# Mixture of experts: the up bias as a 97th row of the product, and one Gelu for three blocks

## The chip, the cores and the metric

The kernel runs on one core of a Trainium2 chip. The metric is the device time of one execution in microseconds (us); less is better. TensorE is called PE below (PEld is its weight loading), VectorE DVE, ScalarE ACT, GpSimd POOL and SyncE SP, as the profile does. SP computes nothing here: its instruction stream issues the DMA transfers. SPq in a row of the trace is that stream.

## The reference

The program is a small model: an image stage, a text stage, attention, a router, and a layer of experts. The change lies in the last one. Cut to what matters, the reference computes there, for 3648 tokens of 192 values, 8 experts with 768 hidden values and 2 experts for each token:

```python
h = einsum('th,efh->etf', xf, Wi) + bi[:, None, :]        # up product and up bias
h = gelu(h)
expert_out = einsum('etf,ehf->eth', h, Wo) + bo[:, None, :]
out = sum over the 2 chosen experts of weight * expert_out
```

## The kernel before

The stages run one after the other; the expert stage is the last. The router has written the rows of the tokens, sorted by expert, to the DRAM tensor `dispatch`, and a table `slots` in SBUF that says for each of 64 slots of 128 rows: where its rows begin, which expert it belongs to, and whether that expert differs from the one of two slots before (`changed`). An expert has about 8 slots in a row. Weights have two buffers, one for even and one for odd slots, so an expert's weights are loaded twice, once for its first slot and once for its second; in the other slots the DMA is issued with the condition `changed` false, moves nothing, and only counts up its semaphore.

For one slot `s` the work is this. PE turns the 128 rows (`turn`, two halves of 96 values, line 2050), DVE copies the turned halves to `xT` (line 2121), PE makes the up product (`up`, line 2062): six blocks of 128 hidden values, each of two products with 96 rows of contraction, in two groups of three blocks (one PSUM bank each). ACT applies Gelu block by block, with the up bias as its per-partition bias operand (line 2109, six instructions a slot). PE makes the down product out of the six blocks (`down_of`, line 2073), DVE adds the down bias (line 2130) and multiplies by the routing weight (line 2136), and POOL adds the 128 result rows to `out` with an indirect DMA (line 2036).

PE's order is written out by hand: up of slot `s`, turn of slot `s + 1`, down of slot `s - 1`. So the down product of a slot stands behind the up product of the next.

All loads of weights and rows are issued by SP, in program order. In each slot SP does `load(s)`: `load_up(s + 1)`, `load_down(s)`, `load_rows(s + 4)`. `load_up` and `load_down` each load two registers out of `slots` first (`weights_of`, lines 1983 and 1984). Then `load_up` waits until the up product of the slot two before is done (`up_done`, lines 1990 and 1991) and until its six Gelus are done (`hidden_ready`, lines 1992 and 1993), since `up_b` is read by the Gelus. Then it issues the load of 96 x 1536 weights (line 1994) and that of the bias, 128 partitions of 6 values (line 1997). Both count up one semaphore, `up_loaded`; PE's `up` waits for 32 counts, that is, for both. `load_down` waits until the down bias of the slot two before was added (line 2004) and issues line 2005; `load_rows` issues line 1980. Each engine runs slots 0 to 7 and 56 to 63 as written out code with constants, and the slots between in a loop of 8 slots a turn, where the values waited for are worked out in registers. For SP it is `load(8)` to `load(55)` that stand in the loop, so the up loads of slots 9 to 56.

Of the kernel before, what the change touches and what calls it, by code (L numbers as in the profile page):

```python
# [1912 lines left out]
def expert_stage(nc, io, slots, wait_carrier):  # L1913
# [7 lines left out]
    with ExitStack() as ctx:  # L1921
# [6 lines left out]
        def sem(name):  # L1928
            return ctx.enter_context(nc.semaphore("moe_" + name))

        ident = sb("ident", [128, 128])
        up_w = sb("up_w", [HALF, 2, 2, F])
        up_b = sb("up_b", [128, 2, FB])
        down = sb("down", [128, 2, (FB + 1) * D])
        x = sb("x", [SLOT, AHEAD, ROW])
        xT = sb("xT", [HALF, 2, 2, SLOT])
        hidden = sb("hidden", [128, 2, FB, SLOT])
        biased = sb("biased", [SLOT, 2, D])
        result = sb("result", [SLOT, 2, D])
# [2 lines left out]
        down_ps = ps("down_ps", [SLOT, 2, 512])  # L1942

        ident_loaded = sem("ident_loaded")
        rows_loaded = [sem("rows_loaded_%d" % i) for i in range(AHEAD)]
        up_loaded = [sem("up_loaded_even"), sem("up_loaded_odd")]
        down_loaded = [sem("down_loaded_even"), sem("down_loaded_odd")]
# [23 lines left out]
        @block.sync  # L1971
        def _(sp):
            sp.dma_start(ident[:], io["ident"]).then_inc(ident_loaded, 16)

            def load_rows(s, i):
                row = sp.value_load(slots[0:1, 0, bass.ds(s, 1)], min_val=0, max_val=SPARE)  # L1976
                if reached(s, AHEAD):
                    sp.wait_ge(added, (s - (AHEAD - 1)) * 16)  # L1978
                    sp.sem_inc(wait_carrier, 1)
                sp.dma_start(x[:, i, :], io["dispatch"][bass.ds(row, SLOT), :]).then_inc(rows_loaded[i], 16)  # L1980

            def weights_of(s):
                expert = sp.value_load(slots[0:1, 1, bass.ds(s, 1)], min_val=0, max_val=EXPERTS - 1)  # L1983
                changed = sp.value_load(slots[0:1, 2, bass.ds(s, 1)], min_val=0, max_val=1)  # L1984
                return bass.ds(expert, 1), changed

            def load_up(s, par):
                expert, changed = weights_of(s)
                if reached(s, 2):
                    sp.wait_ge(up_done, (s - 1) * 2)  # L1990
                    sp.sem_inc(wait_carrier, 1)
                    sp.wait_ge(hidden_ready, (s - 1) * FB)
                    sp.sem_inc(wait_carrier, 1)
                sp.dma_start(up_w[:, par].rearrange("p h f -> p (h f)"),  # L1994
                             io["up_w"][expert].rearrange("e p f -> p (e f)"), cond=changed
                             ).then_inc(up_loaded[par], 16)
                sp.dma_start(up_b[:, par], io["up_b"][expert].rearrange("e p f -> p (e f)"), cond=changed  # L1997
                             ).then_inc(up_loaded[par], 16)

            def load_down(s, par):  # L2000
                expert, changed = weights_of(s)
                if reached(s, 2):
                    sp.wait_ge(bias_added, s - 1)
                    sp.sem_inc(wait_carrier, 1)
                sp.dma_start(down[:, par], io["down_w"][expert].rearrange("e p f -> p (e f)"), cond=changed  # L2005
                             ).then_inc(down_loaded[par], 16)

            def load(s, i):

                if not (isinstance(s, int) and s + 1 >= SLOTS):  # L2010
                    load_up(s + 1, (i + 1) % 2)
                load_down(s, i % 2)
                if not (isinstance(s, int) and s + LEAD >= SLOTS):
                    load_rows(s + LEAD, (i + LEAD) % AHEAD)

            load_rows(0, 0)
            load_up(0, 0)
            for s in range(1, LEAD):
                load_rows(s, s)
            for i in range(AHEAD):  # L2020
                load(i, i)
            with sp.Fori(1, ROUNDS - 1) as k:
                for i in range(AHEAD):
                    load(k * AHEAD + i, i)
            for i in range(AHEAD):
                load(SLOTS - AHEAD + i, i)
# [15 lines left out]
        @block.tensor  # L2042
        def _(pe):
            def turn(s, i, k):

                pe.wait_ge(rows_loaded[i], (k + 1) * 16)
                if reached(s, 2):
                    pe.wait_ge(xT_ready, s - 1)
                for h in range(2):
                    last = pe.transpose(turned_ps[:, i % 2, h * SLOT:(h + 1) * SLOT],  # L2050
                                        x[:, i, h * HALF:(h + 1) * HALF], ident[:])
                last.then_inc(turned, 1)

            def up(s, i, k):
                pe.wait_ge(up_loaded[i % 2], use_of_pair(i, k) * 32)
                pe.wait_ge(xT_ready, s + 1)
                for b in range(2):
                    if reached(s, 2):
                        pe.wait_ge(hidden_ready, (s - 2) * FB + (b + 1) * HB)
                    for m in range(b * HB, (b + 1) * HB):  # L2060
                        for h in range(2):
                            mm = pe.matmul(up_ps[:, (i % 2) * 2 + b, (m - b * HB) * SLOT:(m - b * HB + 1) * SLOT],  # L2062
                                           up_w[:, i % 2, h, m * 128:(m + 1) * 128], xT[:, i % 2, h, :],
                                           start=(h == 0), stop=(h == 1))
                    mm.then_inc(up_done, 1)

            def down_of(s, i, k):
                pe.wait_ge(down_loaded[i % 2], use_of_pair(i, k) * 16)
                pe.wait_ge(hidden_ready, (s + 1) * FB)
                if reached(s, 2):  # L2070
                    pe.wait_ge(bias_added, s - 1)
                for m in range(FB):
                    mm = pe.matmul(down_ps[:, i % 2, 0:D], hidden[:, i % 2, m, :],  # L2073
                                   down[:, i % 2, m * D:(m + 1) * D], start=(m == 0), stop=(m == FB - 1))
                mm.then_inc(down_done, 1)

            def step(s, i, k):

                up(s, i, k)
                if i + 1 < AHEAD:  # L2080
                    turn(s + 1, i + 1, k)
                elif not (isinstance(s, int) and s + 1 == SLOTS):
                    turn(s + 1, 0, k + 1)
                if i > 0:
                    down_of(s - 1, i - 1, k)
                elif reached(s, 1):
                    down_of(s - 1, AHEAD - 1, k - 1)

            pe.wait_ge(ident_loaded, 16)
            turn(0, 0, 0)  # L2090
            for i in range(AHEAD):
                step(i, i, 0)
            with pe.Fori(1, ROUNDS - 1) as k:
                for i in range(AHEAD):
                    step(k * AHEAD + i, i, k)
            for i in range(AHEAD):
                step(SLOTS - AHEAD + i, i, ROUNDS - 1)
            down_of(SLOTS - 1, AHEAD - 1, ROUNDS - 1)

        @block.scalar  # L2100
        def _(act):
            def gelu(s, i, k):
                act.wait_ge(up_loaded[i % 2], use_of_pair(i, k) * 32)
                if reached(s, 2):
                    act.wait_ge(down_done, s - 1)
                for m in range(FB):
                    if m % HB == 0:
                        act.wait_ge(up_done, s * 2 + (m // HB + 1))
                    act.activation(hidden[:, i % 2, m, :],  # L2109
                                   up_ps[:, (i % 2) * 2 + m // HB, (m % HB) * SLOT:(m % HB + 1) * SLOT], ACT.Gelu,  # L2110
                                   bias=up_b[:, i % 2, m:m + 1]).then_inc(hidden_ready, 1)

            over_slots(act, gelu)

        @block.vector
        def _(dve):
            def take_turned(s, i, k):
                dve.wait_ge(turned, s + 1)
                if reached(s, 2):
                    dve.wait_ge(up_done, (s - 1) * 2)  # L2120
                dve.tensor_copy(xT[:, i % 2], turned_ps[:, i % 2, 0:2 * SLOT].rearrange("p (h n) -> p h n", h=2)  # L2121
                                ).then_inc(xT_ready, 1)

            def weigh(s, i, k):
# [14 lines left out]
            def step(s, i, k):  # L2139
# [6 lines left out]
                elif reached(s, 1):  # L2146
                    weigh(s - 1, AHEAD - 1, k - 1)

            take_turned(0, 0, 0)
            for i in range(AHEAD):  # L2150
                step(i, i, 0)
# [27 lines left out]
def _layouts(a):  # L2179
# [99 lines left out]
    out["up_w"] = a["L0_ffn_Wi"].reshape(EXPERTS, F, 2, HALF).transpose(0, 3, 2, 1).reshape(EXPERTS, HALF, 2 * F)  # L2279
    down_w = a["L0_ffn_Wo"].reshape(EXPERTS, D, F // P, P).transpose(0, 3, 2, 1).reshape(EXPERTS, P, -1)  # L2280
    down_b = np.broadcast_to(a["L0_ffn_bo"][:, None, :], (EXPERTS, P, D))
    out["up_b"] = a["L0_ffn_bi"].reshape(EXPERTS, F // P, P).transpose(0, 2, 1)
    out["down_w"] = np.concatenate([down_w, down_b], 2)

    out["earlier"] = np.stack([np.triu(np.ones((PAIR, PAIR)), 1), np.ones((PAIR, PAIR))], 1).astype(np.float32)
# [25 lines left out]
```

## Time and profile before

| | us |
|---|---|
| median of 3 runs | 2215.55 (2213.97 to 2225.15) |
| the profiled execution, its own time | 2217.09 |
| its span, first to last instruction | 2215.3 |
| the expert stage in it, first load to the end | 1827 to 2215 |

The profile is of one execution. All stretches and pieces below are us from the start of its span. Its own time is 1.8 us over its span and 1.5 us over the median of the runs.

### The profile page before, as it was taken

What the parts mean: (1) busy time and instruction counts of PE and PEld (TensorE: products, weight loads), DVE (VectorE), ACT (ScalarE), POOL (GpSimd) and SP (SyncE); (2) the same over time, 40 slices, a digit from 0 to 9 for tenths busy, and PEclk for the clock granted to TensorE, in tenths of its full rate; (3) what the DMA queues carried; (4) which work ended last, traced back from release to release, by engine and by line L of the source; (5) the groups of instructions that cost most, each with busy time, mean ns of one, the idle gap of its engine ahead of it and who ended that gap; (6) DMA issues with size and microseconds to landing.
All of it is one profiled execution on the core that took longest, in us unless ns stands there. A gap on an engine that the chain in (4) does not pass through costs nothing. (4 is left out here: it accounts for less than half of the span.)

```text
span 2215.3 us, 41341 instructions
## 1 busy us (share of the span) xinstructions
PE 1925.1 (87%) x14658; PEld 1496.8 (68%) x14658; DVE 1082.3 (49%) x1979; ACT 930.4 (42%) x1794; POOL 407.7 (18%) x405
## 2 busy tenths in 40 slices
PE   8999989569999994689999999999997618888888
PEld 4666555324454452478888888888886618888888
DVE  6999885056666664344444444444443421111111
ACT  2565654322222220555556555656651303223222
POOL 1000000030100000012221222121221661223223
PEclk9999999879999996689999999999998559989999
DMA  5687867410000002322222222222221125342432
GB/s 136 174 205 200 212 170 186 118 47 14 7 14 6 20 1 58 107 70 62 69 66 72 66 62 67 63 68 69 70 59 41 52 71 130 82 123 46 113 82 30
DMA packets 143009, 182.91 MB, mean 83 GB/s; under 512 B 15933, under 2 KB 114369, under 8 KB 140339
## 3 DMA queue, kind: packets, MB, share of 16 engines
q1 hardware_dynamic: 127766, 167.58, 27.8%
q0 software_dynamic: 15104, 13.58, 3.9%
q8 instruction: 75, 1.23, 0.2%
q14 instruction: 64, 0.52, 0.1%
HBM read 172.49 MB, written 63.08 MB: 106 GB/s over the span
## 5 line engine op out<-in xcount | busy, mean ns | idle before, releaser
L1608 DVE SCALAR_TENSOR_TENSOR img_sb_acc<-img_sb_y,img_sb_par,img_sb_acc 128x3456 f32<-128x3456 f32 x80 | 305.5, 3819 | 2.8
L2062 PE MATMUL moe_ps_up_ps<-moe_sb_xT,moe_sb_up_w 96*128 96x128 f32 x1536 | 200.2, 292 | 40.3 <-DMA moe_sb_up_b<-in_up_b 39.4
L2062 PEld LDWEIGHTS moe_ps_up_ps<-moe_sb_xT,moe_sb_up_w 96*128 96x128 f32 x1536 | 194.4, 206 | 46.7 <-issue 41.5
L2109 ACT ACTIVATE moe_sb_hidden<-moe_ps_up_ps,moe_sb_up_b 128x128 f32<-128x128 f32 x384 | 113.0, 365 | 250.6 <-PE moe_ps_up_ps L2062 250.5
L730 POOL TENSOR_TENSOR att_sb_v_rows<-att_sb_v_rows,att_sb_v_b 114x768 f32<-114x768 f32 x64 | 116.7, 1823 | 510.9 <-DMA att_sb_v_rows<-v_dram 510.9
L902 ACT ACTIVATE att_sb_big<-att_ps_ring_ps,att_sb_qk_b 128x228 f32<-128x228 f32 x256 | 168.5, 693 | 93.1 <-PE att_ps_ring_ps L781 92.8
L781 PE MATMUL att_ps_ring_ps<-att_sb_xnT_high,att_sb_qkv_w_high 128*128 128x228 f32 x768 | 196.6, 280 | 0.0
L781 PE MATMUL att_ps_ring_ps<-att_sb_xnT_high,att_sb_qkv_w_low 128*128 128x228 f32 x768 | 177.5, 314 | 16.3 <-ACT att_sb_big L902 7.0
L255 PE MATMUL txt_ps_ring_ps<-txt_sb_xnT,txt_sb_in_w 96*96 96x512 f32 x384 | 179.2, 614 | 11.0 <-DVE txt_sb_conv L383 9.0
L1362 PE MATMUL img_ps_ring<-img_sb_x,img_sb_w 45*64 45x288 f32 x1920 | 148.0, 463 | 12.8 <-DMA img_sb_sb<-in_img_sb 6.5
L2036 POOL DMA_INDIRECT out_dram<-moe_sb_result,moe_sb_x x64 | 98.9, 1545 | 289.0 <-DVE moe_sb_result L2136 198.9
L781 PEld LDWEIGHTS att_ps_ring_ps<-att_sb_xnT_high,att_sb_qkv_w_high 128*128 128x128 f32 x768 | 151.8, 198 | 0.0
L255 PEld LDWEIGHTS txt_ps_ring_ps<-txt_sb_xnT,txt_sb_in_w 96*96 96x96 f32 x384 | 62.2, 168 | 124.9 <-issue 87.7
L781 PEld LDWEIGHTS att_ps_ring_ps<-att_sb_xnT_high,att_sb_qkv_w_low 128*128 128x128 f32 x768 | 120.9, 196 | 34.5 <-ACT att_sb_big L902 15.1
L2121 DVE COPY moe_sb_xT<-moe_ps_turned_ps 96x256 f32<-96x256 f32 x64 | 26.9, 421 | 231.0 <-PE moe_ps_turned_ps L2050 231.0
L2073 PE MATMUL moe_ps_down_ps<-moe_sb_down,moe_sb_hidden 128*128 128x192 f32 x768 | 136.6, 329 | 0.2 <-issue 0.2
L821 PE MATMUL att_ps_out_ps<-att_sb_probsT,att_sb_v_rows 114*128 114x114 f32 (+1 forms) x1024 | 131.2, 276 | 4.9 <-DVE att_sb_probsT L1013 4.9
L1362 PEld LDWEIGHTS img_ps_ring<-img_sb_x,img_sb_w 45*64 45x64 f32 x1920 | 88.3, 153 | 66.0 <-issue 22.9
L821 PEld LDWEIGHTS att_ps_out_ps<-att_sb_probsT,att_sb_v_rows 114*128 114x128 f32 (+1 forms) x1024 | 115.7, 166 | 18.2 <-DVE att_sb_probsT L1013 6.1
L905 ACT ACTIVATE att_sb_small<-att_ps_ring_ps,att_sb_qk_b 64x228 f32<-64x228 f32 x128 | 87.8, 686 | 92.9 <-PE att_ps_ring_ps L781 91.3
L267 PE MATMUL txt_ps_ring_ps<-txt_sb_ssm,txt_sb_dt_w 96*96 96x512 f32 x288 | 126.2, 593 | 0.0
L2073 PEld LDWEIGHTS moe_ps_down_ps<-moe_sb_down,moe_sb_hidden 128*128 128x128 f32 x768 | 124.9, 193 | 0.5 <-issue 0.4
(180 smaller groups left out, 3530.3 us busy)
## 6 DMA issues: line engine op xcount, KB each, us to landing
moe_sb_down<-in_down_w SPq DMA_DIRECT2D x64, 672.0 KB
moe_sb_up_w<-in_up_w SPq DMA_DIRECT2D x64, 576.0 KB
v_dram<-att_sb_v_tok SPq DMA_DIRECT2D x96, 228.0 KB
att_sb_v_rows<-v_dram SPq DMA_DIRECT2D x64, 342.0 KB
img_taps_dram<-img_sb_taps SPq DMA_DIRECT2D x40, 540.0 KB, 7.7
img_sb_cols<-img_taps_dram SPq DMA_DIRECT2D x40, 540.0 KB, 6.3
img_sb_x<-in_img_x SPq DMA_DIRECT2D x80, 236.2 KB, 4.4
img_sb_y_swapped<-img_sb_y SPq DMA_DIRECT2D x20, 341.7 KB, 8.6
```

The source lines that it names most:

```text
L255: mm = pe.matmul(ring_ps[:, (g * (IN + C) + k) % 4, :], in_w[:, h, k * HALF:(k + 1) * HALF], xnT[:, h, :], start=(h == 0), stop=(h == 1))
L267: mm = pe.matmul(ring_ps[:, (g_now * (IN + C) + IN + m) % 4, :], dt_w[:, c, m * HALF:(m + 1) * HALF], ssm[:, g % 2, c, :], start=(c == 0), ...
L730: pool.tensor_tensor(v_rows[:, j % 2], v_rows[:, j % 2], v_b[:], ALU.add).then_inc(v_ready, 1)
L781: mm = pe.matmul(slot[:, 0:GT], w[:, h, blk, :], x, start=(n == 0), stop=(n == 4))
L821: mm = pe.matmul(out_ps[0:(BIG, SMALL)[h], h, p * PAIR:(p + 1) * PAIR], v_rows[:, j % 2, p, features], probsT[:, p, :], start=True, stop=True)
L902: act.activation(wide[:, 2 * cp + third, :], slot, ACT.Identity, bias=qk_b[:, blk:blk + 1]).then_inc(ring_read, 1)
L1362: mm = pe.matmul(out[full_half(c), h, 0:2 * RPX], w0[64 * h:64 * h + IN_ROWS, dx, :], rows[:, :, dx:dx + REG], start=(dx == 0), stop=(dx = ...
L1608: dve.scalar_tensor_tensor(total, window(s, *ORDER[k]), tap(s, *ORDER[k]), total, ALU.mult, ALU.add).then_inc(dw_tap if k < 8 else dw_done, 1)
L2036: pool.indirect_dma_start(io["out"], bass.IndirectOffsetOnAxis(x[:, i, D:D + 1].bitcast(U32), 0), result[:, i % 2, :], None, compute_op=AL ...
L2062: mm = pe.matmul(up_ps[:, (i % 2) * 2 + b, (m - b * HB) * SLOT:(m - b * HB + 1) * SLOT], up_w[:, i % 2, h, m * 128:(m + 1) * 128], xT[:, i ...
L2073: mm = pe.matmul(down_ps[:, i % 2, 0:D], hidden[:, i % 2, m, :], down[:, i % 2, m * D:(m + 1) * D], start=(m == 0), stop=(m == FB - 1))
L2109: act.activation(hidden[:, i % 2, m, :], up_ps[:, (i % 2) * 2 + m // HB, (m % HB) * SLOT:(m % HB + 1) * SLOT], ACT.Gelu, bias=up_b[:, i % ...
```

## The change

The bias becomes row 96 of the up weights, which get 97 partitions, and `xT` gets a row 96 of ones in its first half, set once. The first of the two products of each block then contracts over 97 rows, the second over 96. The bias row (768 values in one partition, 3 KB) is issued ahead of the 96 rows of weights (576 KB). ACT makes one Gelu over three blocks (128 x 384) without a bias operand, so two instructions a slot for six. `hidden_ready` counts 2 a slot for 6. SP no longer waits for the Gelus in `load_up`, and ACT no longer waits for the loads.

```diff
-        up_w = sb("up_w", [HALF, 2, 2, F])
-        up_b = sb("up_b", [128, 2, FB])
+        up_w = sb("up_w", [HALF + 1, 2, 2, F])
-        xT = sb("xT", [HALF, 2, 2, SLOT])
+        xT = sb("xT", [HALF + 1, 2, 2, SLOT])
...
                 if reached(s, 2):
                     sp.wait_ge(up_done, (s - 1) * 2)
                     sp.sem_inc(wait_carrier, 1)
-                    sp.wait_ge(hidden_ready, (s - 1) * FB)
-                    sp.sem_inc(wait_carrier, 1)
-                sp.dma_start(up_w[:, par].rearrange("p h f -> p (h f)"),
+                sp.dma_start(up_w[HALF:HALF + 1, par, 0, :], io["up_b"][expert], cond=changed
+                             ).then_inc(up_loaded[par], 16)
+                sp.dma_start(up_w[0:HALF, par].rearrange("p h f -> p (h f)"),
                              io["up_w"][expert].rearrange("e p f -> p (e f)"), cond=changed
-                             ).then_inc(up_loaded[par], 16)
-                sp.dma_start(up_b[:, par], io["up_b"][expert].rearrange("e p f -> p (e f)"), cond=changed
                              ).then_inc(up_loaded[par], 16)
...
-                        pe.wait_ge(hidden_ready, (s - 2) * FB + (b + 1) * HB)
+                        pe.wait_ge(hidden_ready, (s - 2) * 2 + (b + 1))
                     for m in range(b * HB, (b + 1) * HB):
                         for h in range(2):
+                            own = slice(0, HALF + 1 - h)
                             mm = pe.matmul(up_ps[:, (i % 2) * 2 + b, (m - b * HB) * SLOT:(m - b * HB + 1) * SLOT],
-                                           up_w[:, i % 2, h, m * 128:(m + 1) * 128], xT[:, i % 2, h, :],
+                                           up_w[own, i % 2, h, m * 128:(m + 1) * 128], xT[own, i % 2, h, :],
                                            start=(h == 0), stop=(h == 1))
...
+            pe.wait_ge(ones_set, 1)
...
-                act.wait_ge(up_loaded[i % 2], use_of_pair(i, k) * 32)
                 if reached(s, 2):
                     act.wait_ge(down_done, s - 1)
-                for m in range(FB):
-                    if m % HB == 0:
-                        act.wait_ge(up_done, s * 2 + (m // HB + 1))
-                    act.activation(hidden[:, i % 2, m, :],
-                                   up_ps[:, (i % 2) * 2 + m // HB, (m % HB) * SLOT:(m % HB + 1) * SLOT], ACT.Gelu,
-                                   bias=up_b[:, i % 2, m:m + 1]).then_inc(hidden_ready, 1)
+                for b in range(2):
+                    act.wait_ge(up_done, s * 2 + (b + 1))
+                    act.activation(hidden[:, i % 2, b * HB:(b + 1) * HB, :].rearrange("p m n -> p (m n)"),
+                                   up_ps[:, (i % 2) * 2 + b, 0:HB * SLOT], ACT.Gelu).then_inc(hidden_ready, 1)
...
-                dve.tensor_copy(xT[:, i % 2], turned_ps[:, i % 2, 0:2 * SLOT].rearrange("p (h n) -> p h n", h=2)
+                dve.tensor_copy(xT[0:HALF, i % 2], turned_ps[:, i % 2, 0:2 * SLOT].rearrange("p (h n) -> p h n", h=2)
...
+            dve.memset(xT[HALF:HALF + 1, :, 0, :], 1.0).then_inc(ones_set, 1)
...
-    out["up_b"] = a["L0_ffn_bi"].reshape(EXPERTS, F // P, P).transpose(0, 2, 1)
+    out["up_b"] = a["L0_ffn_bi"]
```

## Rows read from the trace of the kernel before

**Rows 1.** The page's chain that ended last: shares of the whole span.

```profile
SPq 6%; PE 5%; issue 4%; DMA 3%; DVE 0%; POOL 0%; POOLq 0%; DVEq 0%
```

**Rows 2.** The chain in order of time, 2140 to 2216: start us, us, what.

```profile
2141.39 0.36 SPq L1994
...
2142.05 3.81 DMA moe_sb_up_b<-in_up_b
...
2146.08 5.48 PE moe_ps_up_ps L2062 x24
...
2154.31 2.68 PE moe_ps_up_ps L2062 x24
2156.99 0.22 PE moe_ps_turned_ps L2050 x2
2157.21 1.95 PE moe_ps_down_ps L2073 x12
2159.17 2.68 PE moe_ps_up_ps L2062 x24
...
2208.62 1.54 POOL out_dram L2036
```

**Rows 3.** The same chain, 1953 to 1964, where it runs through SP.

```profile
1954.40 0.02 SPq L1991
...
1954.47 0.03 SPq L1992
...
1954.54 0.02 SPq L1993
...
1954.62 0.16 SPq L1994
...
1954.88 0.08 SPq L1994
...
1960.22 0.07 SPq L1994
```

**Rows 4.** Single source lines of SP: count, shortest/median/longest ns, first and last start.

```profile
L1992 SPq ALU_OP  x48: 32/33/41, 1875.3 to 2158.6; - x48
...
L1993 SPq EVENT_SEMAPHORE  x62: 17/17/17, 1840.1 to 2191.9; - x62
...
L1997 SPq DMA_DIRECT2D moe_sb_up_b<-in_up_b x64: 73/81/1250, 1829.6 to 2192.6; - x64
```

**Rows 5.** SP's own waits, 2180 to 2216: us in total, times, longest.

```profile
SPq L2004 <- DVE moe_sb_biased L2130: 3.1, 1, 3.1
SPq L1993 <- ACT moe_sb_hidden L2109: 0.9, 1, 0.9
```

**Rows 6.** Waits of all engines, 1780 to 2216, same columns.

```profile
PE moe_ps_up_ps L2062 <- DMA moe_sb_up_b<-in_up_b: 39.4, 18, 4.6
```

**Rows 7.** Timeline, 2021 to 2025: start, us, engine, line; in brackets idle before.

```profile
2022.76 0.07 SPq L1997 DMA_DIRECT2D moe_sb_up_b<-in_up_b  x1
...
2023.05 2.16 PE L2062 MATMUL moe_ps_up_ps<-moe_sb_xT,moe_sb_up_w 96*128 96x128 f32 x17 [1.63 <-DMA moe_sb_up_b<-in_up_b]
```

**Rows 8.** Stretches: us, busy PE, PEld, DVE, ACT, POOL, granted clock, DMA share, GB/s.

```profile
1979.60:1982.40 2.80, 2.80 (x13) 2.80 (x14) 0.00 (x0) 0.00 (x0) 0.00 (x0) 0.50 0.88 222
...
1986.00:2012.00 26.00, 26.00 (x204) 26.00 (x203) 5.74 (x17) 8.83 (x31) 7.72 (x5) 1.00 0.26 43
```

**Rows 9.** Timeline, 1987 to 1989, around a down load that follows a new expert.

```profile
1987.65 0.36 DVE L2130 TENSOR_TENSOR moe_sb_biased<-moe_ps_down_ps,moe_sb_down 128x192 f32<-128x192 f32 x1 [1.59 <-PE moe_ps_down_ps L2073]
...
1988.74 0.07 SPq L2005 DMA_DIRECT2D moe_sb_down<-in_down_w  x1
```

**Rows 10.** Timeline of PE in attention, products of 128 and 66 rows in turn.

```profile
1506.32 0.36 PE L802 MATMUL att_ps_score_ps<-att_sb_small 66*114 66x114 f32 x2
1506.52 0.36 PE L801 MATMUL att_ps_score_ps<-att_sb_big 128*114 128x114 f32 x2
1506.72 0.36 PE L802 MATMUL att_ps_score_ps<-att_sb_small 66*114 66x114 f32 x2
```

More of the change, by code:

```diff
@@ L1944, in expert_stage @@
         ident_loaded = sem("ident_loaded")
+        ones_set = sem("ones_set")
         rows_loaded = [sem("rows_loaded_%d" % i) for i in range(AHEAD)]
@@ L2068, in down_of @@
                 pe.wait_ge(down_loaded[i % 2], use_of_pair(i, k) * 16)
-                pe.wait_ge(hidden_ready, (s + 1) * FB)
+                pe.wait_ge(hidden_ready, (s + 1) * 2)
                 if reached(s, 2):
```

## The prediction

> **What bounds the kernel now.** I first read the page's chain that ended last. It runs through SP's own instructions for 6% of the span, more than through PE [rows 1]; 6% of 2215.3 is 133 us, and in order of time these pieces lie in the expert stage. So the question for that stage is not how long the products take, but how fast SP can walk through its list of loads.
>
> The second view is the chain in order of time. Where it runs through SP, one slot of SP (one up load to the next) takes 1960.22 - 1954.88 = 5.34 us [rows 3], although no piece of it moves data: these are register loads, address work, waits already met, and DMAs with a false condition. Where it runs through PE, one slot takes 2159.17 - 2154.31 = 4.86 us: up 2.68, turn 0.22, down 1.95, with nothing between [rows 2]. SP is the slower of the two by about half a microsecond a slot. PE loses time to other things, and then waits for SP again.
>
> The third view is who waits. PE's up product waited 39.4 us in 18 places for the bias load [rows 6], which is the second load of the pair and the last count that `up` needs. Two kinds of place are in that sum. In a slot with no new expert PE starts right behind SP: the bias load is issued at 2022.76 and the up product starts at 2023.05 [rows 7]; SP was simply late. At a new expert PE waits some 4 us more for the data: issue at 2142.05, 3.81 us of DMA, up product at 2146.08 [rows 2]. That up product then takes 5.48 us for 2.68, since after the idle time the granted clock is 0.50, the 1.2 GHz level; in a stretch without a stop it is 1.00, the 2.4 GHz level [rows 8].
>
> The fourth view is SP's own waits. The answer for the tail, 2180 to 2216, has 3.1 us behind the down bias and 0.9 us behind the Gelus [rows 5], and the answer for the whole stage has no more of either. So up to the last expert's loads SP never waits for PE, ACT or DVE: it runs flat out, and each load of a new expert comes when SP gets to it. The last new expert is the one of 2141.39; from there PE runs without a wait to its last product, and POOL's last addition at 2208.62 ends the kernel [rows 2]. The end is thus the time at which SP issues that load, plus a tail that PE sets.
>
> **The change part by part.**
>
> *The wait that goes.* In the loop it is two SP instructions: a register operation (line 1992, x48) and the wait itself (line 1993, x62) [rows 4]. From start to start they are 1954.47 to 1954.54 and 1954.40 to 1954.47 (line 1991 is the same kind of instruction), 0.07 us each [rows 3]. In the loop 0.14 us a slot goes, in the written out slots, where the value is a constant, 0.07. Up to the load at 2141.39, that of slot 53, these are 45 loop loads (slots 9 to 53) and 7 written out ones (2 to 8): 45 x 0.14 + 7 x 0.07 = 6.8 us. What the wait stood for, the Gelus, costs SP nothing before the tail [rows 5], so no stall goes with it, and behind slot 53 PE sets the pace: the 0.9 us there are worth nothing.
>
> *The order of the two loads.* At the last new expert the weights were issued at 2141.39 and the bias 0.66 us later [rows 2]. Now the weights are second. Their issue is 0.66 later against SP's clock. What ends the wait changes too: the 128 small pieces of the bias no longer stand behind the weights. How much earlier the weights alone land no row shows, since both loads count up one semaphore. Bounds: they cannot have landed later than the bias, 2145.86, so 4.47 us after their issue is the most, and the new delay at most 0.66. The least: with the pieces worth a whole microsecond the weights landed at 2144.9 and PE gains 0.3; I take that as the far end, a quarter of the 3.81. A transfer of 3 KB ahead of 576 KB is 1/192 of the bytes; if the row goes through one of the 16 DMA engines it is 1/12 of that engine's 36 KB, at most 4.47 / 12 = 0.37 us more. I take +0.4 us, between -0.3 and +1.0. The Trainium skill (DMA: Bandwidth & Descriptors, "Why a DMA increments its semaphore by 16 and not by 1") says that a DMA issued by SP uses as many engines, up to 16, as divide the slowest dimension of both sides, so that a row handed over as one piece uses one; no row here shows how the row of 768 is split. By it the 0.37 would be paid in full, and the sum below would be some 0.3 us later.
>
> *SP's new brush with the down bias.* The down load of slot 26 went out at 1988.74, 0.73 us after the bias it waits for was added (1987.65 + 0.36) [rows 9]. About 0.3 of that is its own address work (an up load takes 1954.62 to 1954.88 for the same steps [rows 3]), so the wait was met with 0.4 to spare. After the change SP is 0.28 earlier there (two slots of 0.14) and PE 0.4 later: SP would wait 0.3 us at this expert. The other experts I looked at have more room. I add 0.3 us, 0 to 0.7.
>
> *The bias load as an instruction.* One of its 64 issues took 1250 ns [rows 4], 0.9 more than the 0.34 to 0.36 of an issue that moves data [rows 2]; it lies ahead of slot 53, so it is in the end. With one piece to hand over for 128 it may not come again: 0 to -0.9, I take -0.4. Address work I take as equal: two loads before, two after.
>
> *PE.* 97 rows for 96 add no column, and PE's time here goes by columns: 24 records in 2.68 us are 0.112 each for 128 columns [rows 2], and records of 66 and 128 rows in turn take 0.20 for two of 114 columns [rows 10], 0.88 ns a column against 0.87. So I cost it at nothing; the other price is a rival below.
>
> *ACT.* Two Gelus for six. The next slot's up product and the turn lie between a Gelu and the down product that needs it, and at the very end the down product of slot 62 (1.95 us) covers the last three [rows 2]. Nothing on the path, gain or loss. The ones row and its wait are set while PE waits for its first rows.
>
> *Sum:* -6.8 + 0.4 + 0.3 - 0.4 = -6.5 us. From the profiled execution's own 2217.09 that is 2210.6. The median of the runs lies 1.5 lower, so I predict 2209 us, 0.3% less. With all bounds the sum is -8.7 to -4.8.
>
> **The rivals.**
>
> *SP's time is taken back.* SP may not be bound by its instructions but by their arrival: the chain has 4% of "issue" [rows 1], time in which an engine waits for nothing shown. If at each turn of the loop SP waits for its code until a time of its own, what it saved in the eight slots before is lost. Against it: the loop's slots also lose the time where the chain shows instruction after instruction. Only the last turn's saving, 5 x 0.14 = 0.7, would be left: 2214.8.
>
> *More goes than the wait.* If the row's address takes no register work at all, one step like the 0.16 us piece at 1954.62 [rows 3] goes in 52 loads: 8.3 us more, 2201. Nothing in the rows says that a row's address is simpler than that of 128 partitions.
>
> *PE pays for the odd row.* The 97 and 96 rows alternate, 11 switches in a slot. If each switch let the array run empty, the price is bounded by how long a record outlasts the next one's start: two records with starts 0.10 apart last 0.36, one 0.26, so 0.16 a switch [rows 10], 1.8 us a slot. It decides from 6.5 / 11 = 0.6 us a slot on, 0.05 a switch: then the 11 slots of the tail eat the gain. At half the bound, 0.9 a slot, PE becomes the bound: 64 x 0.9 = 58, less the 39 of waiting that it swallows [rows 6]: 19 us slower, about 2235. Against it: rows 10 themselves, and the turn (128 rows) that follows an up product (96 rows) and precedes a down product without a gap [rows 2]. The Trainium skill (TensorEngine Tiling, "Key Properties") has a rule of this shape: changing the tiling mode drains the array. By that rule it would be slow only if 96 and 97 rows were two modes; rows 2 and 10 speak against that.
>
> **How the numbers follow.** Forecast 0.62; taken back 0.20; more 0.12; PE 0.06. Half a per cent, 11 us, is about what a measurement of this kernel can tell from no change. The forecast and the case of time taken back both lie within it. Faster by more: most of the case "more" and a little of the forecast's far end, 0.11. Slower by more: most of the PE case, 0.05. Same: 0.84. The range 2203 to 2215.5 holds the forecast with its bounds, the taken back case and some of "more".
>
> **What would show it.** Lines 1992 and 1993 gone, and one SP slot in the middle of an expert at 5.20 for 5.34. PE's slot still 4.86, up 2.68. At a new expert PE starts some 4.4 us behind the weights' issue, later against the pair's first issue than before. The last such load, 2141.39 before, some 6.5 earlier; the tail from PE's start there unchanged at 69 us. ACT's busy time falls and the end does not notice. I would be wrong if SP's slot did not shrink, if it shrank by far more than 0.14, or if PE's slot grew.

## The result, and the profile after

The changed kernel takes 2199.34 us (median of 4 runs, 2193.37 to 2201.46) against 2217.41 for the kernel before (4 runs): a ratio of 0.9911, with a 95% interval of 0.9885 to 0.9938. The forecast was 2209 us, 0.3% less than before, and its range ended at 2203. The gain is about three times the one forecast. The profiled execution took 2201.46 us, its span 2199.6.

The page's chain that ended last looks as in [rows 1]; SP's instructions still carry a large piece of it:

```profile
SPq 7%; PE 6%; issue 3%; DMA 1%; DVE 0%; POOL 0%; POOLq 0%; DVEq 0%
```

The chain in order of time around the last new expert, from 2120 (start us, us, what; it answers to [rows 2]):

```profile
2124.59 0.29 SPq L1992
2125.18 4.72 DMA moe_sb_up_w<-in_up_w
...
2130.13 5.40 PE moe_ps_up_ps L2061 x24
...
2138.52 2.68 PE moe_ps_up_ps L2061 x24
2141.20 0.22 PE moe_ps_turned_ps L2048 x2
2141.42 1.95 PE moe_ps_down_ps L2072 x12
2143.37 2.68 PE moe_ps_up_ps L2061 x24
```

A slot of PE is 2143.37 - 2138.52 = 4.85 us, as before, and the up product of 97 rows is 2.68, as before. The last pair of loads goes out 16.8 us earlier (2124.59 for 2141.39). So the products did not change; SP's pace did. The same chain further ahead, where it runs through SP for one slot (L1992 is now the bias load; it answers to [rows 3]):

```profile
2025.60 0.02 SPq L1991
...
2025.66 0.16 SPq L1992
...
2025.92 0.07 SPq L1992
...
2031.04 0.07 SPq L1992
```

One slot of SP, the one from the load of slot 35 to that of slot 36, is 2031.04 - 2025.92 = 5.12 us; the same slot took 5.27 before (the 5.34 of [rows 3] belong to another). Lined up slot by slot with before, the loop's slots up to 53 fall into two groups. Five of them, slots 17, 25, 33, 41 and 49, lost 2.8 to 3.4 us each, 15.4 us in all; these are the ones behind the loop's jump back. The other 40 lost 0.145 us in the median, as forecast, though single ones scatter from 0.66 us longer to 0.67 shorter; together they lost 6.7. Here is that jump in the chain of the kernel before, which the prediction did not show:

```profile
2114.60 0.05 SPq L2022
2114.66 2.52 issue
2117.18 0.07 SPq L2022
```

And the same place after:

```profile
2013.25 0.04 SPq L2020
2013.29 0.22 issue
2013.51 0.07 SPq L2020
```

Before, SP does nothing for 2.52 us between the jump and the next instruction; after, for 0.22. From the jump's start to the next instruction's start, the five jumps took 3.03, 2.49, 2.94, 2.82 and 2.57 us before, and 0.30, 0.27, 0.26, 0.26 and 0.26 after: 13.85 against 1.35. The view of DMA queues tells what SP waited for (queue, kind: packets, MB, share of 16 engines' time). Before, 1930 to 2140:

```profile
q1 hardware_dynamic: 8289, 13.77, 22.9%
q0 software_dynamic: 5040, 3.44, 15.3%
q14 instruction: 20, 0.16, 0.2%
```

After, the same stretch:

```profile
q1 hardware_dynamic: 7908, 15.90, 27.0%
q0 software_dynamic: 5424, 3.70, 16.9%
```

The queue q14 brings code; that it is SP's is read from its packets, which begin at the same places of SP's loop in each turn. It moved 20 packets of 8 KB in these four turns of before and none in the same stretch of after (the last one ahead of it begins at 1926.6). The program of SP is fetched again on every turn before, and stays where it is after. Counted in the two traces from jump to jump, SP's loop has 301 instructions before and 285 after; the 16 are the register operation and the wait of eight slots. Seven more went ahead of the loop. In before the fetches begin at about the 33rd, 160th and 288th instruction of the loop, some 128 apart, and two more begin at the jump itself.

The Trainium skill (Runtime: NRT & Kernel Launch, "Instruction fetch mechanics") says that a taken branch whose target is outside the window of two pages held stalls until the page is fetched. The trace of before agrees on the stall, 2.5 to 3.0 us. Whether a loop of a given length is fetched again depends here on where it lies; the runs below show that.

### The profile page after: what moved, and what is told of

The parts are those of the page before. It is cut to its first block and busy times, and to the rows that moved or that the text cites. A ratio compares the mean times of both kernels' runs of the same rounds, so it can differ in the third digit from the quotient of the medians.

```text
span 2199.6 us, 40897 instructions
## 1 busy us (share of the span) xinstructions
PE 1919.6 (87%) x14658; PEld 1493.1 (68%) x14658; DVE 1083.3 (49%) x1980; ACT 881.2 (40%) x1538; POOL 407.7 (19%) x405
## 5 line engine op out<-in xcount | busy, mean ns | idle before, releaser
L2061 PE MATMUL moe_ps_up_ps<-moe_sb_xT,moe_sb_up_w 97*128 97x128 f32 (+1 forms) x1536 | 195.2, 286 | 26.0 <-DMA moe_sb_up_w<-in_up_w 25.8
L730 POOL TENSOR_TENSOR att_sb_v_rows<-att_sb_v_rows,att_sb_v_b 114x768 f32<-114x768 f32 x64 | 116.6, 1822 | 519.2 <-DMA att_sb_v_rows<-v_dram 519.2
L2061 PEld LDWEIGHTS moe_ps_up_ps<-moe_sb_xT,moe_sb_up_w 97*128 97x128 f32 (+1 forms) x1536 | 190.8, 201 | 30.2 <-issue 24.0
L781 PE MATMUL att_ps_ring_ps<-att_sb_xnT_high,att_sb_qkv_w_low 128*128 128x228 f32 x768 | 176.9, 312 | 16.8 <-ACT att_sb_big L902 7.0
L2107 ACT ACTIVATE moe_sb_hidden<-moe_ps_up_ps 128x384 f32<-128x384 f32 x128 | 62.9, 491 | 290.1 <-PE moe_ps_up_ps L2061 290.1
L1022 DVE COPY att_sb_v_tok<-att_ps_v_ps 114x512 f32<-114x512 f32 x96 | 66.1, 689 | 119.7 <-PE att_ps_v_ps L790 119.7
```

The costliest lines, as they stand in the source:

```text
L730: pool.tensor_tensor(v_rows[:, j % 2], v_rows[:, j % 2], v_b[:], ALU.add).then_inc(v_ready, 1)
L781: mm = pe.matmul(slot[:, 0:GT], w[:, h, blk, :], x, start=(n == 0), stop=(n == 4))
```

## The experiments

Two theories were set against each other. *Place*: most of the gain comes from where SP's loop lies among the stretches of 128 instructions in which its code is fetched, and an instruction more or less ahead of the loop does the same. *Work*: the gain comes from what the change takes out of SP's loop, ACT or the transfers, and placing other instructions ahead of it changes nothing. For moving the loop, instructions that only count up a semaphore were put into SP's program in the routing stage, ahead of a wait of some 69 us, so that their own time is covered.

All ratios are against the kernel before on the same chip (medians 2220.44, 2217.07 and 2218.47 us in the three sets).

**Before, moved by 64.** The kernel before, with nothing of the change:

```diff
+            for _ in range(64):
+                sp.sem_inc(moved, 1)
             sp.wait_ge(pad_at_ready, 1)
```

> The kernel before, with 64 more SP instructions that only count up an unused semaphore, issued while SP waits some 69 us for the router, so that they cost nothing there and only move SP's later code by 64 places. Place theory (in the trace of before each turn of SP's loop fetches code again, and the loop of 301 instructions pokes 13 past a boundary of 128 instructions; after the change it ends 16 short of one): moved by 64 the loop lies between fewer boundaries, the five jumps back fall from some 2.8 us to 0.3, and the kernel is some 15 us faster, near 2202. Size theory (a loop of 301 is too long, one of 285 is not, wherever they lie): no change, 2217. Theory that the gain came from the Gelu wait, the order of the loads or the Gelus: no change, 2217.

2204.27 us, ratio 0.9932 (0.9911 to 0.9952), close to the 2202 expected. Its jumps take 0.28, 0.26, 0.25, 0.25, 0.25 us, and its view of queues, 1930 to 2140, has no line for code:

```profile
q1 hardware_dynamic: 9184, 15.80, 27.0%
q0 software_dynamic: 5191, 3.54, 15.4%
```

About three quarters of the gain are there without the change.

**After, moved by 32.** The same lines with 32 in place of 64, in the changed kernel.

> The kernel after the change, with 32 such SP instructions ahead of the expert stage. Place theory: the loop of 285 now pokes past a boundary, the jumps back cost 2.5 to 3 us again, the kernel loses some 15 us, near 2214. Size theory and the theory of the Gelu wait: no change, 2199.

2220.68 us, ratio 1.0005 (0.9989 to 1.0020). The jumps are back at 2.47 to 3.06 us, and the gain is gone. It is 6.7 us slower than the 2214 expected. Its jumps add up to 13.85 us as those of before do, but the five slots that they stand in take 9.7 to 10.7 us, those of before 8.4 to 8.9: the place also decides what the stops inside a turn cost.

**After, with the second wait back.**

```diff
                     sp.sem_inc(wait_carrier, 1)
+                    sp.wait_ge(hidden_ready, (s - 1) * 2)
+                    sp.sem_inc(wait_carrier, 1)
```

> The kernel after the change, but SP waits again for the Gelus in the up load: the bias stays a 97th row and a Gelu still takes three blocks. 16 instructions come back into the loop, 7 ahead of it, so it lies about as before. Place theory: the wait itself costs 0.14 us a slot, 7 us, and the jumps 15, so 2217 to 2221. Size theory: the same. Theory that the order of the loads or the Gelus gave the rest: only the 7 us come back, 2206.

2216.27 us, 0.9983 (0.9968 to 0.9999). Its loop has 293 instructions: the value awaited is the one that the other wait already has, so only the wait itself comes back, 8 instructions a turn and not the 16 that were expected. Jumps 2.48 to 3.22 us.

**The same, moved by 64.**

> The one before, moved by 64 SP instructions. Place theory: the jumps are cheap again although the loop has 301 instructions, and what is left against the kernel after the change is the wait alone, 7 us: near 2206. Size theory: as the one before, 2217 to 2221.

2197.37 us, 0.9905 (0.9882 to 0.9927). The wait is in the loop and the kernel is as fast as the changed one. The 7 us expected for the wait were a miss, in part because only half of its instructions are back. In each of the three pairs of kernels that differ in place alone (before, after, and after with the wait back, each as it is and moved), place is worth 0.7 to 0.9%. What the work is worth on top cannot be told from the times, since the intervals of the three kernels without stops (0.9932, 0.9911 and 0.9905) overlap; the traces show some 5 us, in the table below.

**After, moved by 8 and by 24.** By the count, some 15 places were free behind the loop's end in after; 8 should fit and 24 should not.

> The kernel after the change, its SP code moved by 8 places. The first fetch inside the loop comes at about the 45th instruction after its start, the next 128 and 256 further on, so the loop of 285 ends 16 short of the third. Place theory: moved by 8 it still ends 8 short; jumps back of 0.3 us and no fetches in the turns, 2199. If it is only that any move away from the place after the change is slow: jumps of 2.5 to 3 us, some 2215.

> The same, moved by 24. Place theory: the loop now pokes 8 instructions past the third boundary; jumps back of 2.5 to 3 us, fetches in each turn, some 15 to 20 us more than the kernel after the change, near 2217. Size theory: as the kernel after the change, 2199.

By 8: 2211.7 us; by 24: 2216.98 (one run each). The first was a miss: its jumps take 2.6 to 3.55 us and code is fetched in its turns, 1930 to 2140:

```profile
q1 hardware_dynamic: 7195, 14.28, 23.4%
q0 software_dynamic: 5040, 3.44, 14.7%
q14 instruction: 21, 0.17, 0.3%
```

So 8 places decide over some 12 us (one run, which lies outside the 2193 to 2201 of after), but the boundary is not where the count of fetches put it. A fetch in that trace begins right at the jump, as if SP took its code a few instructions ahead; that was not tried further.

**After, the weights first.**

```diff
-                sp.dma_start(up_w[HALF:HALF + 1, par, 0, :], io["up_b"][expert], cond=changed
-                             ).then_inc(up_loaded[par], 16)
                 sp.dma_start(up_w[0:HALF, par].rearrange("p h f -> p (h f)"),
                              io["up_w"][expert].rearrange("e p f -> p (e f)"), cond=changed
                              ).then_inc(up_loaded[par], 16)
+                sp.dma_start(up_w[HALF:HALF + 1, par, 0, :], io["up_b"][expert], cond=changed
+                             ).then_inc(up_loaded[par], 16)
```

> The kernel after the change, but with the two loads in their old order: the weights first, then the bias row. Same number of SP instructions, same place. If the order costs what the trace after says (the pair's first issue to PE's start some 0.6 us longer at a new expert), that interval goes back from 5.5 to 4.7 us at the last new expert, and the end comes 0.3 to 0.8 us earlier: not to be told from 2199 in the time, only in the trace. If the row ahead of the weights helps PE, as rows of a bias behind them would hold it up, the interval grows.

2188.95 us (one run). At the last new expert PE starts 4.60 us behind the pair's first issue for 5.54, 0.94 less. Not all of this is the order's: at the same expert the seven kernels that issue the row first, with SP's registers read twice, show 4.97 to 5.96 us, 5.3 in the mean, and the three that issue the weights first 4.60 to 5.09, 4.8 in the mean. So the order costs about 0.5 us there. Most of the difference in time is not the order's: the stage began 9.5 us earlier in this execution (1824.53 for 1834.06), behind code that is the same, and from its first up load to the end it took 362.60 us for 365.58, of which 1.7 lie in the tail. Where SP no longer sets the pace, below, the order is worth nothing that can be told apart.

**After, six Gelus again**, still without a bias of their own:

```diff
-                    act.activation(hidden[:, i % 2, b * HB:(b + 1) * HB, :].rearrange("p m n -> p (m n)"),
-                                   up_ps[:, (i % 2) * 2 + b, 0:HB * SLOT], ACT.Gelu).then_inc(hidden_ready, 1)
+                    for m in range(b * HB, (b + 1) * HB):
+                        last = act.activation(hidden[:, i % 2, m, :],
+                                              up_ps[:, (i % 2) * 2 + b, (m - b * HB) * SLOT:(m - b * HB + 1) * SLOT],
+                                              ACT.Gelu)
+                    last.then_inc(hidden_ready, 1)
```

> The kernel after the change, but with a Gelu for each block again (six a slot, without a bias operand, each half counted once when its third is done). The forecast costed the Gelus at nothing, since PE has other work between a Gelu and the down product that needs it: ACT's busy time in the stage goes from 63 to some 110 us, and the stage, first load to the end, stays at 365 us within 3. If the longer Gelu gave part of the gain, it grows by 5 or more.

2197.4 us (one run). The groups by line on ACT, 1822 to 2216 (busy us, mean ns | idle before): before, after, and this kernel, in that order.

```profile
L2109 ACT ACTIVATE moe_sb_hidden<-moe_ps_up_ps,moe_sb_up_b 128x128 f32<-128x128 f32 x384 | 113.0, 365 | 250.6 <-PE moe_ps_up_ps L2062 250.5
```

```profile
L2107 ACT ACTIVATE moe_sb_hidden<-moe_ps_up_ps 128x384 f32<-128x384 f32 x128 | 62.9, 491 | 290.1 <-PE moe_ps_up_ps L2061 290.1
```

```profile
L2108 ACT ACTIVATE moe_sb_hidden<-moe_ps_up_ps 128x128 f32<-128x128 f32 x384 | 78.7, 277 | 272.4 <-PE moe_ps_up_ps L2061 272.4
```

A Gelu of 128 columns takes 277 ns without the bias and 365 with it (283 and 368 where both count up the semaphore), so most of ACT's saving is the bias and not the joining. The expectation had put all of it on the joining (some 110 us of busy time, measured 78.7). Neither reaches the end: ACT waits for PE throughout, and the stage takes 363.50 us for 365.58, within the 3 us expected.

**SP's registers kept.** If SP's instructions are the bound, taking more of them away must bring more. The registers that the up load of a slot reads from SBUF are passed on to the down load of the same slot, one iteration later, which had read them again. It was done to the changed kernel, to it with the weights first, and to the kernel before.

```diff
-                expert, changed = weights_of(s)
+                expert, changed = own = weights_of(s)
...
-            def load_down(s, par):
-                expert, changed = weights_of(s)
+            def load_down(s, par, own):
+                expert, changed = own or weights_of(s)
...
+                own = None
                 for i in range(AHEAD):
-                    load(k * AHEAD + i, i)
+                    own = load(k * AHEAD + i, i, own)
```

> The kernel after the change, with less SP work: the expert's number and the changed flag that the up load of a slot reads out of the table are kept in their registers for the down load of that slot, instead of being read again (in the loop for seven of eight slots). If SP's instruction stream sets the pace, as the forecast said, a slot costs SP some 1.0 us less, 4.2 for 5.2, which is below PE's 4.85: PE then sets the pace, loads of a new expert are issued early enough that PE no longer stops for them, and the stage falls by 30 us or more, to some 2168. If something else sets the pace (the code fetches alone, or the transfers), it falls by less than 10, to 2190 or above.

> The kernel with the registers kept, with the weights issued ahead of the bias row. PE sets the pace there, and a load of a new expert is issued early; where PE still stops for one, 0.6 to 0.9 us less each, so 2158 to 2164 for 2163.6. If the order is hidden now, 2163.6.

> The kernel before the change, with the bias in the Gelu and the wait for the Gelus, but with the registers kept. If what the change gave was SP's time and the place of SP's loop alone, nothing of it is left once SP has time to spare: 2160 to 2170, as with the change. If the bias row or the long Gelu give PE something of their own, it stays 5 or more above 2163.6.

The changed kernel with it: 2163.64 us, 0.9759 (0.9743 to 0.9775); with the weights first as well 2162.45, 0.9752 (0.9736 to 0.9769), the best of all; the kernel before with it 2165.63, 0.9768 (0.9751 to 0.9784). SP's loop of the first has 243 instructions, that of the last 259, and in both the jumps take 0.3 us. So the 2.3% that the kernel before gains are not all register loads: the stops went too, and moving alone had given 0.7% of it. SP now waits for others (SP's own waits, 1830 to 2216: us, times, longest):

```profile
SPq L2003 <- DVE moe_sb_biased L2133: 39.8, 48, 4.5
...
SPq L1991 <- PE moe_ps_up_ps L2067: 1.5, 2, 0.7
```

and PE hardly stops. Its stretch 1840 to 2140 (us, busy PE, PEld, DVE, ACT, POOL, granted clock, DMA share, GB/s):

```profile
1840.00:2140.00 300.00, 298.87 (x2332) 297.51 (x2332) 67.42 (x184) 60.43 (x123) 92.78 (x60) 1.00 0.47 104
```

In before and after the same stretch has 268.72 and 277.98 us of PE, at a mean granted clock of 0.95. With SP out of the way the three kernels lie within 3.2 us, and the intervals of their ratios overlap: bias row, order and joined Gelus are then worth some 3 us, 0.15%, or nothing. Which of the two stays open: each of the four runs of the kernel before with registers kept (from 2164.96) is above each run of the other two (up to 2164.82).

## Why the prediction was wrong

Its picture of the bound held: SP's stream sets the pace up to the last new expert's load, and PE sets the rest. One reading in it is not right: a slot of SP does move data, since the load of the slot's rows has no condition and is issued in every slot (line 1980, 0.34 us an issue). The account in the profiled executions, from the first up load of the expert stage (us; the last new expert is that of slot 53):

| kernel | first load to slot 53's | to PE's up product | from there to the end | sum |
|---|---|---|---|---|
| before | 312.45 | 4.69 | 69.19 | 386.33 |
| before, moved by 64 | 297.37 | 5.09 | 68.48 | 370.94 |
| after | 290.53 | 5.54 | 69.52 | 365.58 |
| after, moved by 32 | 315.24 | 5.16 | 69.27 | 389.66 |
| after, registers kept | 259.77 | 5.59 | 65.95 | 331.31 |

The stage gained 20.75 us; its start came 5.1 us later in that one execution of after, out of stages that the change does not touch, and the span is 15.6 shorter.

*The step that failed*: the sum took SP's stops for code as a fixed part of its pace. Its only thought of them was the rival "SP's time is taken back": it saw the 4% of "issue" in [rows 1] and asked whether waiting for code could swallow the saving. It used neither the chain through a jump, where 2.52 us stand at one place, nor the line of the code queue, and never asked whether those stops could go. From before to before moved by 64 they are worth 312.45 - 297.37 = 15.1 us, with no instruction of the loop changed; 12.6 of it are the five jumps (13.85 for 1.29), most of the rest shorter stops inside the turns. The sum put this at nothing. Nothing was taken back.

*The wait that goes*: forecast 6.8 us. From before moved by 64 to after, both without the stops, SP's way to slot 53 is 297.37 - 290.53 = 6.84 us shorter. That this meets the forecast so closely is in part luck. Added up over SP's instructions in the two traces, the 97 that went, with the short gaps between instructions, give 7.6 us, the issues of the pair of loads 1.8, and gaps of SP over 0.15 us, waits and stops, 0.9; against that, the 265 register loads take 3.1 us longer (76.5 for 73.4), and other issues 0.4. Why the register loads take longer no run shows. With the second wait back and the loop moved the way is 292.13: a single instruction of the two costs 1.6 us, where 52 times 0.07 would be 3.6.

*The order of the loads*: forecast +0.4, -0.3 to +1.0. PE starts 5.54 us behind the pair's first issue, against 4.69 before and 5.09 in before moved: +0.85 or +0.45; over all kernels with this order it is about +0.5, so the term was about right. The pieces it was made of were not all so. The DMA packets in the trace of before show the last piece of the bias ending at 2145.28 and the last of the weights at 2145.23: the 128 small pieces held nothing up. In after the row of 768 goes as one packet of 3072 bytes, so it is not split, and the last packet of the weights ends 4.22 us behind their issue (2129.40 for 2125.18) against 3.84 before.

*SP and the down bias*: forecast 0.3 us in the way. SP's own waits after, 1830 to 2216:

```profile
SPq L2002 <- DVE moe_sb_biased L2127: 6.4, 5, 3.3
SPq L1991 <- PE moe_ps_up_ps L2061: 0.7, 1, 0.7
```

The longest, 3.3, is the tail's, that of [rows 5]. Of the other four only one, 0.7 us at 1951, lies ahead of slot 53: the far end of what was forecast, but at slot 20 and not at slot 26. It is already in the 6.84. The other three come behind slot 53's load, where PE sets the pace, and cost nothing.

*The long issue of the bias* (1250 ns, [rows 4]), forecast 0 to -0.9, did not return; the longest issue of line 1992 is 308 ns. It seems to go with the bias of 128 pieces: in the traces each of the three kernels that load it so has one such issue (1250, 1115 and 1062 ns), and none of the ten with the row has one. With the shorter issues of the row, 0.27 to 0.31 us for 0.33 to 0.35, the pair's issues lost the 1.8 us above, twice the far end of this term.

*PE pays for the odd row*: no. The up product of 97 and 96 rows in turn takes 2.68 us and the slot 4.85. *More goes than the wait*: no. The bias row's address still takes register work: the piece of 0.16 us at line 1992 stands in the chain above, and the slots without a jump lost 0.145 in the median, not 0.3. This rival's number, 2201, came near the measured time for a reason that it did not have. *ACT*: as forecast, nothing; its busy time fell from 113.0 to 62.9 us and the run with six Gelus ends no later.

The sum's bounds were also added up wrongly: with the terms as stated they are -8.0 and -5.1, not -8.7 and -4.8. The measured change, 18.1 us less, lies far outside either.

Open: at which instruction exactly the loop begins to be fetched again (moving by 8 was already too much), and why the stops at a jump and inside a turn differ from place to place.

## What to carry to other kernels

When a sequencer's own stream sets the pace, follow the chain through one jump of its loop and look for packets of code in the turns: a small edit ahead of the loop or in it can make such stops come or go, and a gain that comes so belongs to the place and not to the edit. Test that with a twin in which the loop is moved by instructions whose time a wait covers. Then lift the bound rather than trim it: reading registers once instead of twice, the end of the stops included, was worth 2.3% on the kernel before, and left the change itself worth some 3 us or nothing.

## What the runs showed of the hardware that was not expected

A loop of 301 instructions on SP ran without any code fetch in its turns in one place, and lost about 3 us a turn in another, most of it at the jump; one of 285 did both as well. Its code came in packets of 8 KB, some 128 instructions apart. A Gelu of 128 columns costs 85 to 88 ns more with a bias operand than without (368 against 283, 365 against 277). Records of 97 and 96 rows in turn cost PE nothing.
